# One-hots built from column numbers in PSUM, and a last layer in one block, in a four-layer graph network on one core

## The edit

In the relation sums, the column numbers are copied once into a PSUM tile `iota`, and the one-hot instruction reads them there instead of in SBUF. The other operand stays in SBUF.

In the last layer, the three blocks of code become one, `channel_layer`. Tables of node blocks 0 and 1 are made first; the transpose and the product for block b + 2 then stand within row b of the first half of the dense sum. Transposes read the normalized features directly (the row of ones for the bias is written once into `ht`). `tp` serves the transposes, the products and the turning back. The mix is written for 25 blocks and runs twice: behind the first half's turn and behind the second's; the output is stored in two parts. The loads of the mix's weights stand behind the first three rows of counts. The count buffers' and lists' SBUF (`aidx`, `list_idx` and others) is freed after the second layer, which makes room.

```diff
 gather_sum:
+        iota = t.ps("iota", [P, P])
...
-                    v.tensor_tensor(oh[q][:, :, :], net.iota[:, None, :].to_broadcast([P, G, P]),
+                    v.tensor_tensor(oh[q][:, :, :], iota[:, None, :].to_broadcast([P, G, P]),
                                     net.dloc[:, bass.ds(w0, G)].unsqueeze(2).to_broadcast([P, G, P]),
...
+                done(v.tensor_copy(iota[:, :], net.iota[:, :]))
                 done(v.memset(acc[:, :], 0.0))
...
-def channel_tables(net, h, own, table):
...
-def channel_mix(net, acc, own):
...
+def channel_layer(net, norm, acc, own, table):
+    halves = ((0, 25), (25, NB))
...
+        ps = t.ps("ps", [P, most])
+        tp = t.ps("tp", [P, 512])
+        product, row = tp[:, 0:5 * D], tp[0:D, 512 - P:512]
...
             def _(sp):
+                sp.sem_inc(cnt_free, RING)
+                for b0, b1 in halves:
+                    for b in range(NBU):
+                        sp.wait_ge(cnt_free, 1).then_inc(cnt_free, -1)
+                        sp.dma_start(cnt[n % RING][:, 0:cols], count_rows[b, :, b0 * P:b0 * P + cols]
+                                     ).then_inc(loaded[n % RING], 16)
...
+                for b0, b1 in halves:
+                    sp.wait_ge(mixed, 1).then_inc(mixed, -1)
+                    sp.dma_start(node_view(net.out)[:, b0:b1, :], net.x[:, b0:b1, :]).then_inc(stored, 16)
+                sp.wait_ge(stored, 32)
...
             def _(pe):
+                def turn_row(b):
+                    if b:
+                        pe.wait_ge(scaled, 1).then_inc(scaled, -1)
+                    pe.transpose(row, norm.blocks[:, b, :], net.ident[:, :]).then_inc(row_turned, 1)
+
+                def products(b):
+                    pe.wait_ge(copied, 1).then_inc(copied, -1)
+                    pe.matmul(product, ht[b % 2][:, :], ws[:, :], start=True, stop=True).then_inc(done, 1)
+
+                for b in TWO:
+                    turn_row(b)
+                    products(b)
+                for b0, b1 in halves:
+                    for b in range(NBU):
+                        pe.wait_ge(loaded[n % RING], 16).then_inc(loaded[n % RING], -16)
+                        for c in range(0, cols, 512):
+                            if c == 3 * 512 and b0 == 0 and b + 2 < NB:
+                                turn_row(b + 2)
+                            ins = pe.matmul(ps[:, c:min(c + 512, cols)], table[:, b, :],
+                                            cnt[n % RING][:, c:min(c + 512, cols)], start=b == 0, stop=b == NBU - 1)
...
+                        if b0 == 0 and b + 2 < NB:
+                            products(b + 2)
...
             def _(s):
+                for b in range(NB):
+                    s.wait_ge(done, 1).then_inc(done, -1)
+                    s.activation(own[:, b, :], product[:, 0:3 * D], ACT.Relu).then_inc(kept, 1)
...
             def _(v):
+                def tables():
+                    for b in range(NB):
+                        v.wait_ge(row_turned, 1).then_inc(row_turned, -1)
+                        v.tensor_copy(ht[b % 2][0:D, :], row).then_inc(copied, 1)
                         v.wait_ge(kept, 1).then_inc(kept, -1)
+                        v.tensor_scalar(table[:, b, :], product[:, 3 * D:5 * D], 0.0, net.isqrt[:, b:b + 1], ALU.max,
                                         ALU.mult).then_inc(scaled, 1)
...
+                def sums(b0, b1):      # copy of ps, then the turned blocks, each with a wait for its own end
+                def mix(b0, b1):       # the instructions of channel_mix on 25 blocks
...
+                tables()
+                v.wait_ge(mix_loaded, 64)
+                for b0, b1 in halves:
+                    sums(b0, b1)
+                    mix(b0, b1)
```

More of the change, by code:

```diff
@@ L1774, in _ @@
                 done(v.tensor_tensor(net.x[:, :, :], net.x[:, :, :], h[:, 0:NB, :], ALU.add))
-def channel_tables(net, h, own, table):
+def channel_layer(net, norm, acc, own, table):
     nc, a = net.nc, net.a
+    RING = 3
+    halves = ((0, 25), (25, NB))
+    used = lambda b1: min(b1, NBU)
+    most = 25 * P
+    wide = 2 * D
     with Mem(nc, "ch") as t:
         ws = t.sb("ws", [D + 1, 5 * D])
-        hs = [t.sb(f"hs{q}", [P, D + 1]) for q in TWO]
-        nb = [t.sb(f"nb{q}", [P, 1]) for q in TWO]
         ht = [t.sb(f"ht{q}", [D + 1, P]) for q in TWO]
[L1784 to L1788, removed]
+        cnt = [t.sb(f"cnt{r}", [P, most]) for r in range(RING)]
+        wa = t.sb("wa", [P, 3, D])
+        w3 = t.sb("w3", [P, 3, 3])
+        lg = t.sb("lg", [P, 25, 3])
+        at = t.sb("at", [P, 25, 3])
+        pr = t.sb("pr", [P, 25, 3])
+        mx = t.sb("mx", [P, 25])
+        turn = norm.sq[:, :, :].rearrange("p b d -> p (b d)")
+        tmp = norm.blocks[:, 0:25, :]
+        ps = t.ps("ps", [P, most])
+        tp = t.ps("tp", [P, 512])
+        product, row = tp[:, 0:5 * D], tp[0:D, 512 - P:512]
+        some = 512 // wide
+        target = by_block(acc)
+        count_rows = net.count_d[0:NU * LD].rearrange("(b p c) -> b p c", p=P, c=LD)
+        sem = lambda name: net.sem("ch_" + name)
+        loaded = [sem(f"loaded{r}") for r in range(RING)]
+        cnt_free, summed, moved, turned, taken = (sem(x) for x in ("cnt_free", "summed", "moved", "turned", "taken"))
+        weights_loaded, mix_loaded, row_turned, copied, done, kept, scaled = (
+            sem(x) for x in ("weights_loaded", "mix_loaded", "row_turned", "copied", "done", "kept", "scaled"))
+        logits, squashed, shifted, raised = (sem(x) for x in ("logits", "squashed", "shifted", "raised"))
+        mixed, stored = sem("mixed"), sem("stored")
         with nc.Block() as block:
@@ new lines, in products @@
+                def products(b):
+                    pe.wait_ge(copied, 1).then_inc(copied, -1)
+                    pe.matmul(product, ht[b % 2][:, :], ws[:, :], start=True, stop=True).then_inc(done, 1)
+                pe.wait_ge(weights_loaded, 160)
+                for b in TWO:
+                    turn_row(b)
+                    products(b)
+                n = 0
+                for b0, b1 in halves:
+                    blocks = used(b1) - b0
+                    cols = blocks * P
+                    for b in range(NBU):
[5 more added lines that the diff above has]
+                                            cnt[n % RING][:, c:min(c + 512, cols)], start=b == 0, stop=b == NBU - 1)
+                        if b < NBU - 1:
+                            ins.then_inc(cnt_free, 1)
+                        else:
+                            ins.then_inc(summed, 1)
+                        if b0 == 0 and b + 2 < NB:
+                            products(b + 2)
+                        n += 1
+                    if b0 == 0:
+                        pe.wait_ge(scaled, 1).then_inc(scaled, -1)
+                    pe.wait_ge(moved, 1).then_inc(moved, -1)
+                    pe.sem_inc(cnt_free, 1)
+                    for i, k0 in enumerate(range(0, blocks, some)):
+                        if i:
+                            pe.wait_ge(taken, 1).then_inc(taken, -1)
+                        for k in range(k0, min(k0 + some, blocks)):
+                            ins = pe.transpose(tp[:, (k - k0) * wide:(k - k0 + 1) * wide],
+                                               turn[:, k * P:(k + 1) * P], net.ident[:, :])
+                        ins.then_inc(turned, 1)
+                    pe.wait_ge(taken, 1).then_inc(taken, -1)
@@ new lines, in _ @@
+            @block.scalar
+            def _(s):
+                for b in range(NB):
+                    s.wait_ge(done, 1).then_inc(done, -1)
+                    s.activation(own[:, b, :], product[:, 0:3 * D], ACT.Relu).then_inc(kept, 1)
+                for _ in halves:
+                    s.wait_ge(logits, 1).then_inc(logits, -1)
+                    s.activation(lg[:, :, :], lg[:, :, :], ACT.Sigmoid).then_inc(squashed, 1)
+                    s.wait_ge(shifted, 1).then_inc(shifted, -1)
+                    s.activation(at[:, :, :], at[:, :, :], ACT.Exp).then_inc(raised, 1)
@@ L1851, in channel_mix @@
-def channel_mix(net, acc, own):
[L1852 to L1909, removed]
-                for i in range(3):
-                    done(v.tensor_tensor(tmp[:, :, :], own[:, :, i * D:(i + 1) * D],
-                                         at[:, :, i:i + 1].to_broadcast([P, NB, D]), ALU.mult))
-                    done(v.tensor_tensor(net.x[:, :, :], net.x[:, :, :], tmp[:, :, :], ALU.add))
-                v.sem_inc(mixed, 1)
@@ new lines, in sums @@
+                def sums(b0, b1):
+                    blocks = used(b1) - b0
+                    cols = blocks * P
+                    v.wait_ge(summed, 1).then_inc(summed, -1)
+                    v.tensor_copy(turn[:, 0:cols], ps[:, 0:cols]).then_inc(moved, 1)
+                    for k0 in range(0, blocks, some):
+                        k1 = min(k0 + some, blocks)
+                        v.wait_ge(turned, 1).then_inc(turned, -1)
```

(7 more changed lines are left out.)

94 lines of the change are left out of this document (46 added, 48 removed).

## The program it belongs to

```
h = relu(layernorm(x)); x = x + L2(h)      # twice: hw = h @ W[rel] for 24 relations,
                                           # sum of hw[src, rel] over each dst, / degree, relu
h = relu(layernorm(x)); x = x + L3(h)
# L3: self_low, self_high, identity = relu(h @ W.T + b), three of them
#     table = relu(h @ W_neigh.T + b) * deg**-0.5, and the same for "high"
#     neigh = segment_sum(table[src], dst) / max(deg, 1)
#     low = self_low + neigh_low; high = self_high - neigh_high
#     logits = [low.w_low, high.w_high, identity.w_mlp]
#     att = softmax(sigmoid(logits) @ W_att.T / 3)
#     rst = 3 * (att0 * low + att1 * high + att2 * identity)
```

## Baseline

| | before |
|---|---|
| median of the timed runs (3) | 14033.08 us (14031.82 to 14033.41) |
| profiled execution | 14016.92 us, span 14015.4 us |
| relation sums, first to last fetch | 8693.4 to 10815.7 us and 10998.0 to 13110.7 us |
| last layer's tables | 13165.8 to 13373.8 us |
| last dense sum, two halves and turns | 13380.9 to 13933.4 us |
| mix and store | 13934.1 to 14015.4 us |

### Its profile

One profiled execution on the slowest core, in us unless ns is written; L12 is line 12 of the kernel. 1 busy time (PEld: TensorE's weight loads), 2 busy tenths in 40 slices (PEclk: granted clock), 3 DMA queues, 4 the chain that ended last, 5 costly groups with the idle time before them and its releaser, 6 DMA issues. The chain is left out here.

```text
span 14015.4 us, 154885 instructions
## 1 busy us (share of the span) xinstructions
PE 7345.0 (52%) x27414; PEld 5002.7 (36%) x27414; DVE 7365.5 (53%) x15655; ACT 3395.4 (24%) x7069; POOL 8457.6 (60%) x8196
## 2 busy tenths in 40 slices
PE   4577767776777772035551297333333533333387
PEld 4344444444444441025551033333333333333233
DVE  6688888888888884647772002222223222222301
ACT  0244444444444442036661001000000100000100
POOL 1366666666666662877777501777776477777300
PEclk9888888888888886556665698555555655555588
DMA  1344444444444448036661285111111311111065
GB/s 23 91 140 143 141 142 144 139 145 140 143 140 142 140 142 65 10 105 181 182 182 53 85 294 190 25 26 25 26 25 24 128 26 26 26 26 26 11 243 212
DMA packets 1037353, 1462.78 MB, mean 104 GB/s; under 512 B 518414, under 2 KB 733934, under 8 KB 1011937
## 3 DMA queue, kind: packets, MB, share of 16 engines
q1 hardware_dynamic: 651986, 1075.95, 24.6%
q0 software_dynamic: 284800, 382.51, 10.2%
q10 hardware_dynamic: 100368, 2.41, 0.8%
HBM read 946.06 MB, written 512.36 MB: 104 GB/s over the span
## 5 line engine op out<-in xcount | busy, mean ns | idle before, releaser
L1522 POOL DMA_INDIRECT l2s_got<-rel_d,l2s_idx x3232 | 3252.5, 1006 | 1899.4 <-POOLq L1519 1006.0
L1548 PE MATMUL l2s_ps<-l2s_got,l2s_oh 128*128 128x65 f32 (+1 forms) x6464 | 1473.2, 421 | 2797.5 <-PEq L1546 2790.4
L873 PE MATMUL edge_z<-edge_w,edge_feats 128*128 128x512 f32 x3232 | 2092.0, 735 | 877.7 <-PEq L870 877.7
L1548 PEld LDWEIGHTS l2s_ps<-l2s_got,l2s_oh 128*128 128x128 f32 x6464 | 1409.0, 330 | 2863.0 <-issue 2863.0
L793 POOL DMA_INDIRECT rows_d<-edge_rows,edge_place x1624 | 1657.3, 1021 | 1100.1 <-POOLq L791 661.4
L1223 DVE TENSOR_TENSOR net_acc<-net_acc,l2s_ps 128x65 f32 (+1 forms) x3232 | 720.4, 223 | 2735.8 <-DVEq L1570 1877.4
L1241 POOL DMA_INDIRECT count_d<-all_list_val,all_list_idx x1568 | 1821.0, 1161 | 503.4 <-issue 464.2
L785 POOL DMA_INDIRECT edge_gath<-h_d,edge_idx x1624 | 1652.9, 1018 | 495.0 <-issue 494.7
L1354 PE MATMUL at_ps<-at_msg,at_oh 128*128 128x128 f32 x3520 | 746.3, 399 | 879.8 <-PEq L1350 863.3
L876 PE MATMUL edge_z<-edge_products,edge_oh_dstT 128*128 x3232 | 1155.5, 445 | 0.0
L876 PEld LDWEIGHTS edge_z<-edge_products,edge_oh_dstT 128*128 128x128 f32 x3232 | 737.4, 228 | 1010.2 <-issue 1010.2
(11 more groups left out here) (364 smaller groups left out, 10171.3 us busy)
## 6 DMA issues: line engine op xcount, KB each, us to landing
at_rows<-rows_d SPq DMA_DIRECT2D x444, 528.0 KB
count_d<-edge_zero SPq DMA_DIRECT2D x202, 994.0 KB
l1s_cnt<-count_d SPq DMA_DIRECT2D x49, 1600.0 KB, 6.3
l3s_cnt<-count_d SPq DMA_DIRECT2D x49, 1600.0 KB, 6.3
rel_d<-l2t_out SPq DMA_DIRECT2D x100, 768.0 KB, 3.3
l1s_cnt<-count_d SPq DMA_DIRECT2D x49, 1536.0 KB, 6.0
l3s_cnt<-count_d SPq DMA_DIRECT2D x49, 1536.0 KB, 6.0
edge_drow<-loc_d SPq DMA_DIRECT2D x203, 256.0 KB
```

What stands on the lines that cost most here:

```text
L873: pe.matmul(z[p % 2][:, t, :], feats[q][:, j * P:(j + 1) * P], w[:, :], start=True, stop=False, skip_group_check=True)
L1522: pool.indirect_dma_start(out=got[r][:, j, 0:cols], out_offset=None, in_=table, in_offset=bass.IndirectOffsetOnAxis(ap=idx[i][:, k:k + 1], ...
L1548: ins = pe.matmul(ps[q][:, j, 0:wide], oh[q][:, j, :], got[r][:, j, 0:wide], start=True, stop=True)
```

## Forecast, written ahead of the run

GpSimd's indirect-DMA issue was taken to bound the relation sums, a chain of handovers the tables, and TensorE the dense halves. The terms summed to -381.9 us, from 14033.1 to 13651 us, range 13610 to 13720.

## Timing with the edit

Faster: a run takes 2.9% less time than it did.

The kernel after takes 13614.99 us (median of 4 runs, 13611.15 to 13631.16), against 14032.45 us before (4 runs, 13999.49 to 14033.41). The ratio is 0.971, with a 95% interval from 0.9693 to 0.9727. The forecast was 13651 us, in a range from 13610 to 13720. The profiled execution took 13631.16 us, 385.8 us less than that of before.

The account below looks back on a forecast made before the run.

Parts of the forecast that it names:

- Fetch and one-hots clash, and PSUM ends it: Relation sums: with column numbers in PSUM, every fetch takes the median 952 ns instead of mean 1006, -174.5 us.
- The first rival: Relation sums: the clash stays since `dloc` is still read from SBUF, the PSUM step gives nothing, 13826 us; chance 9%.
- Tables leave the front of the dense sum: Last layer: only blocks 0 and 1 stay ahead of the dense sum, 8.5 us instead of 215.1, so -206.6 us.
- TensorE's work in the rows: First dense half: transpose and product add 0.69 us in each of 48 rows, +33.1 us, ceiling 84.5 us.
- The two waits cost nothing: First-half rows: transpose's wait for the earlier table and product's wait for a copy are covered by dense products, 0 us.
- The second rival: First-half rows: the waits show, 0.5 us for each of 96, 48 us in all, 13699 us; chance 12%.
- The clock: Dense halves of the last layer: TensorE's stretch runs at granted clock 1.00, so the added row work costs 33.1 us.
- The third rival: Last layer: short pieces keep TensorE's clock low through both dense halves, +547 us, 14198 us; chance 3%.
- The end: Last layer's end: mix weights' wait -5.7 us, half the mix -26.6, store -3.5, waits of 13 turned copies +1.3.
- From the profile to the timed runs: Whole kernel: the median of runs lies 16.2 us above the profiled time, so 14033.1 - 381.9 = 13651 us.

Follow-up runs that it names:

- part 1 alone: Kernel before with only the column numbers read from PSUM, last layer as before: 13843.66 us against 14024.63 us, ratio 0.9873.
- places exchanged: Kernel after, but column numbers stay in SBUF and each group's eight places are copied into PSUM ahead of the one-hots: 13610.46 us (one run).
- the copy: Kernel after plus a VectorE copy of 128 x 2048 elements, SBUF to SBUF, behind each group's one-hots: 13887.52 us (one run).
- bare wait: Kernel after with the product for block b + 2 directly behind its transpose, so no dense product covers the copy between: 13650.7 us (one run).

## Afterwards

### Why the prediction was right, step by step

- **Fetch and one-hots clash, and PSUM ends it**: right. Forecast -174.5 us, measured -178.9 in the trace, and -181 for part 1 alone in timed runs (-167.8 in its trace). The reading of two fetches in the earlier trace rows held for all 319 that took over 1 us: each ends 0.82 us behind the end of the one-hots. The first rival (the clash stays, as `dloc` is still in SBUF) is refuted by part 1 alone, and that it doesn't matter which operand moves by the places exchanged. What I inferred later, that only two-input instructions hold a fetch up, was wrong, as the copy showed; nothing in the prediction hung on it. Two readings of the earlier trace rows were loose, without effect on the sum: of VectorE's 2735.8 us idle, 853.3 are its own spacing and 1877.4 the wait for TensorE, and GpSimd's idle time has a long piece ahead of each of the two sums, not one.
- **Tables leave the front of the dense sum**: right, -208.2 against -206.6. The first two blocks took 6.9 us instead of 8.5: the dense product starts once the table of block 0 is there, while block 1 is still being scaled.
- **TensorE's work in the rows**: right, +31.4 against +33.1. A row grew by 6.03 - 5.37 = 0.66 us, where I had 0.69; the transpose is nearer 0.11 us (13002.05 to 13002.16) than 0.16. The three more weight loads a row did not show, as the earlier trace rows had said: 142.09 us of loads lie under 295.21 us of matmuls.
- **The two waits cost nothing**: right. Neither has idle time in the covered rows, and one of them, laid bare, costs 0.81 us a row. The second rival had put 0.5 us on each covered wait; it doesn't happen.
- **The clock**: it was 1.00 in both halves but for their first products, and 1.00 in the rows with the bare wait too. The third rival didn't happen.
- **The end**: mix -27.9 against -26.6, since the small instructions shrank too (0.24 us instead of 0.32); store -3.8 against -3.5; the mix's weights no longer waited for. Each of the 13 copies of turned blocks cost 0.12 us more (2.19 us from one to the next instead of 2.07), where I had 0.1. These shares of the end are read from the one profiled execution; no experiment took them apart.
- **From the profile to the timed runs**: the weakest step. The sum was 4 us off within the profiled executions, but the median of the timed runs lay 36 us below the forecast, near the lower end of the range. I had carried over that the median lies 16.2 us above the profiled execution; after the change it lies 16.2 us below. The traces show executions that differ by some 15 us in the stretch before the edge pass, which would do for the offset after the change; what put the profiled execution before below its median stays open, since its first fetch is as late (489.6 us). So such an offset belongs in the range, not in the sum. That the sum came within 4 us is partly luck too: both profiled executions happen to have the longer of the two early stretches.

### What to carry to other kernels

Where GpSimd's indirect DMAs set the pace, compare their mean with their median: the difference times their number is the most that VectorE's instructions beside them can cost, and one operand of a two-operand instruction in PSUM took it away in both places where it was tried. A copy from SBUF to SBUF can cost more than such an instruction of the same length. A chain of handovers between engines can be hidden in another loop's rows if each wait has a longer piece of work of the waiting engine in front of it; the price is then only the work itself. Look for every stage with the same bound: the step was worth nearly as much again (162 us beside 179) in one that the change had left alone.

### What the runs showed of the hardware that was not expected

- An indirect DMA that starts beside an instruction with two SBUF operands ends 0.82 us behind that instruction's end (all 319 of over 1 us before; 0.84 us in the scatters). Beside a copy of 2048 elements from SBUF to SBUF there are two ways: 316 fetches that started after the copy ended 0.82 us behind it, and 88 that had started up to 0.52 us before it (one 0.03 us after) ended 0.12 us behind it.
- In the run with the copy, the excess was 268 us for 404 copies, 1.5 times that of the one-hots before (176 us), at about the same duration (1.25 and 1.23 us): 404 fetches were held up instead of 319, by 671 ns in the mean instead of 557.
- The median of the same indirect DMA was 952 ns in four of the kernels (before, after, places exchanged, bare wait) and 955 ns in the six others. With 3232 of them this is 10 us. The cause stays open.
- VectorE read a repeated fp32 operand from PSUM as fast as from SBUF: 1225 against 1227 ns for 1024 elements, and 1221 ns with the other operand there.
